# Four field blocks crossed with four others by a second layout, batch on partitions, in a recommendation tower

## The diff under test

Blocks 10 to 13 crossed with blocks 0 to 3 were 16 groups; they leave the list, which then has 112. In their place stand 16 "turned" items, each a block j of 0 to 3 and a quarter t of the samples. TensorE now holds the samples' fields as weights and streams the pairs' matrices, so 128 samples lie on partitions and 16 pairs of 64 numbers along the row. VectorE multiplies by `emb`, the gathered fields of blocks 10 to 13 as they were before the transpose, in an instruction of the same size. The sum over 64 numbers then lies along the row and is made by ScalarE (nine items, 16 copies of 128x64 with an accumulated output each) or by GpSimd (seven items, six additions each, of 512, 256, 128, 64, 32 and 16 outputs a partition). Turned items follow every second group from the start of block 13 on. Near the end TensorE transposes the sums and VectorE adds them to `z_sb`. The order of K's tiles and the places of the weights follow.

```diff
-GROUPS = [(k, j) for k in range(NK) for j in range(k + k % 2)]
+S0 = 10
+NJ = 4
+TURNED = [(j, t) for j in range(NJ) for t in range(BT)]
+GROUPS = [(k, j) for k in range(NK) for j in range(k + k % 2) if k not in range(S0, S0 + 4) or j >= NJ]
 NG = len(GROUPS)
 FIRST_GROUP = [next((g for g, x in enumerate(GROUPS) if x[0] == k), 0) for k in range(NK)]
 NT = 2 * NG
+ITEMS = []
+for g, (k, j) in enumerate(GROUPS):
+    ITEMS += [("group", g)]
+    n = (g - FIRST_GROUP[S0 + 3]) // 2
+    if g % 2 == 1 and 0 <= n < len(TURNED):
+        ITEMS += [("turned", TURNED[n])]
+NI = len(ITEMS)
+ITEM = {x: i for i, x in enumerate(ITEMS)}
+assert NI == NG + len(TURNED)
+ON_POOL = [TURNED[n] for n in (4, 6, 8, 10, 11, 13, 15)]
+ON_ACT = [x for x in TURNED if x not in ON_POOL]
+K_AT = {}
+for what, n in ITEMS:
+    at = n if what == "group" else n[0]
+    if (what, at) not in K_AT:
+        K_AT[what, at] = sum(4 if w == "turned" else 1 for w, _ in K_AT)
+NP = NG + 4 * NJ
...
+FIRST_ITEM = {k: ITEM["group", FIRST_GROUP[k]] for k in range(4, NK)}
 FILLS = [("block", 1)]
-for g, (k, j) in enumerate(GROUPS):
-    FILLS += [("block", n) for n in range(4, NK) if g == FIRST_GROUP[n]]
-    FILLS += [("group", g)]
+for i in range(NI):
+    FILLS += [("block", k) for k in range(4, NK) if i == FIRST_ITEM[k]]
+    FILLS += [("turned z", 0)] if i == NI - 1 else []
+    FILLS += [("item", i)]
...
+def turned_z_row(j, side, f):
+    return 2 + side, 32 * (f // 2) + 32 - 2 * NJ + 2 * j + f % 2
...
-        k_sb = sb("k_sb", [P, NG, P])
+        k_sb = sb("k_sb", [P, NP, P])
...
+        z_turned = rest2[:].rearrange("p i w -> p (i w)").rearrange("p (t s m) -> p t s m", t=BT, s=2)
...
-                    sp.wait_ge(t_made, CHUNK * (q - 1))
+                    sp.wait_ge(t_made, CHUNK * (q - 1) - 4)
...
+                if k == S0:
+                    pool.wait_ge(f_transposed, LOOKED_UP[-1] + 1)
+                    nc.gpsimd.memset(z_turned, 0.0).then_inc(z_turned_zeroed, 1)
...
+            pool.wait_ge(z_turned_zeroed, 1)
+            for n, x in enumerate(ON_POOL):
+                j, t = x
+                pool.wait_ge(p_made, ITEM["turned", x] + 1)
+                tile = turned_tile(x)
+                for at, w in enumerate((32, 16, 8, 4, 2)):
+                    if at > 0:
+                        pool.wait_ge(folded, 5 * n + at)
+                    nc.gpsimd.tensor_tensor(tile[:, :, 0:w], tile[:, :, 0:w], tile[:, :, w:2 * w],
+                                            ALU.add).then_inc(folded, 1)
+                pool.wait_ge(folded, 5 * (n + 1))
+                pairs = tile.rearrange("p (s a b) e -> p s a b e", s=2, a=4)
+                at = 32 - 2 * NJ + 2 * j
+                nc.gpsimd.tensor_tensor(z_turned[:, t, :, :].rearrange("p s (a m) -> p s a m", a=4)[:, :, :, at:at + 2],
+                                        pairs[:, :, :, :, 0], pairs[:, :, :, :, 1], ALU.add).then_inc(turned_on_pool, 1)
...
+            def sum_turned(x):
+                j, t = x
+                act.wait_ge(p_made, ITEM["turned", x] + 1)
+                tile = turned_tile(x)
+                for s in range(2):
+                    for f in range(8):
+                        _, row = turned_z_row(j, s, f)
+                        last = nc.scalar.activation(tile[:, 8 * s + f, :], tile[:, 8 * s + f, :], ACT.Copy,
+                                                    accum_out=z_turned[:, t, s, row:row + 1])
+                last.then_inc(turned_on_act, 1)
...
-            for k in range(NK):
+            for k in range(4):
                 copy_fields(k)
+            for i, (what, n) in enumerate(ITEMS):
+                for k in range(4, NK):
+                    if i == FIRST_ITEM[k]:
+                        copy_fields(k)
+                if what == "turned" and n in ON_ACT:
+                    if n == ON_ACT[0]:
+                        act.wait_ge(z_turned_zeroed, 1)
+                    sum_turned(n)
...
+            def add_turned_z():
+                dve.wait_ge(z_transposed, 1)
+                nc.vector.tensor_tensor(z_sb[:, 2:4, :], t_ps[:, FILL["turned z", 0] % T_SLOTS, :, :], z_sb[:, 2:4, :],
+                                        ALU.add).then_inc(z_turned_added, 1)
...
+            def slot_to_multiply(i):
+                dve.wait_ge(t_made, i + 1)
+                if i >= P_SLOTS:
+                    what, n = ITEMS[i - P_SLOTS]
+                    if what == "group":
+                        dve.wait_ge(summed, n // BATCH_G + 1)
+                    elif n in ON_ACT:
+                        dve.wait_ge(turned_on_act, ON_ACT.index(n) + 1)
+                    else:
+                        dve.wait_ge(turned_on_pool, ON_POOL.index(n) + 1)
+            def multiply_turned(x):
+                j, t = x
+                i = ITEM["turned", x]
+                slot_to_multiply(i)
+                n = GATHERED.index(S0)
+                if x == TURNED[0]:
+                    for block in range(4):
+                        dve.wait_ge(gathered[n + block], 128)
+                fields = emb[:, n:n + 4, t:t + 1, :].rearrange("p c o w -> p o c w").broadcast_to([P, 2, 4, 2 * EMBED])
+                nc.vector.tensor_tensor(prod[:, i % P_SLOTS, :, :].rearrange("p s (c w) -> p s c w", c=4),
+                                        t_ps[:, FILL["item", i] % T_SLOTS, :, :].rearrange("p s (c w) -> p s c w", c=4),
+                                        fields, ALU.mult).then_inc(p_made, 1)
...
+                if i == NI - 1:
+                    add_turned_z()
+                if what == "group":
+                    multiply(n)
+                else:
+                    multiply_turned(n)
...
+            def transpose_turned_z():
+                pe.wait_ge(turned_on_pool, len(ON_POOL))
+                pe.wait_ge(turned_on_act, len(ON_ACT))
+                slot_free(pe, FILL["turned z", 0])
+                for s in range(2):
+                    for t in range(BT):
+                        last = nc.tensor.transpose(t_ps[:, FILL["turned z", 0] % T_SLOTS, s, P * t:P * (t + 1)],
+                                                   z_turned[:, t, s, :], ident[:])
+                last.then_inc(z_transposed, 1)
...
+            def contract_turned(x):
+                j, t = x
+                i = ITEM["turned", x]
+                slot_free(pe, FILL["item", i])
+                at = K_AT["turned", j]
+                if t == 0:
+                    wait_for_k(at, 4)
+                for side in range(2):
+                    half = slice(64 * side, 64 * side + 64)
+                    for a in range(0, P, 32):
+                        last = nc.tensor.matmul(t_ps[a:a + 32, FILL["item", i] % T_SLOTS, side, :],
+                                                feat[half, j, P * t + a:P * t + a + 32],
+                                                k_sb[half, at:at + 4, :].rearrange("p c w -> p (c w)"),
+                                                start=True, stop=True, tile_position=(64 * side, a))
+                last.then_inc(t_made, 1)
...
+            m = 0
+            for i, (what, n) in enumerate(ITEMS):
+                if i == 3:
                     look_up_fields(LOOKED_UP[2], 0, len(STEPS))
                 for k in range(4, NK):
-                    if g == FIRST_GROUP[k]:
+                    if i == FIRST_ITEM[k]:
                         transpose_fields(k)
-                contract(g)
-                m, rest = divmod(g - SUM_LAG, BATCH_G)
-                late = m * BATCH_T % ROUND == 0
-                if rest == BATCH_G - 1 and m >= 0 and not late:
+                if i == NI - 1:
+                    transpose_turned_z()
+                if what == "group":
+                    contract(n)
+                else:
+                    contract_turned(n)
+                late = 1 if m * BATCH_T % ROUND == 0 else 0
+                if ITEM["group", BATCH_G * (m + 1) - 1] <= i - SUM_LAG - late:
                     sum_batch(m)
-                if rest == 0 and m > 0 and (m - 1) * BATCH_T % ROUND == 0:
-                    sum_batch(m - 1)
+                    m += 1
...
-            pe.wait_ge(p_made, NG - 2)
+            pe.wait_ge(p_made, NI - 1)
             for n in (0, 1):
                 sum_h1((0, 1), n)
-            for m in range((NG - 1 - SUM_LAG + 1) // BATCH_G, NG // BATCH_G):
+            for m in range(m, NG // BATCH_G):
                 sum_batch(m)
+            pe.wait_ge(z_turned_added, 1)
...
```

More of the change, by code:

```diff
@@ L38 @@
 NT = 2 * NG
+ITEMS = []
[15 more added lines that the diff above has]
+NP = NG + 4 * NJ
 CHUNK = 8
-NQ = NG // CHUNK
-ZT = 64
-NZ = NT // ZT
+NQ = NP // CHUNK
+NZ = (FIELDS * (FIELDS - 1) // 2 + 16) // P
 BATCH_T = 4
 BATCH_G = BATCH_T // 2
-ZG = ZT // 2
 ROUND = 128
-NR = NT // ROUND
 SHORT = [3, 6, 9, 10, 13, 16]
@@ L168, in dlrm_tower @@
         z_made = sem("z_made")
+        z_turned_zeroed = sem("z_turned_zeroed")
+        folded = sem("folded")
+        turned_on_pool = sem("turned_on_pool")
```

(99 more changed lines are left out.)

## What the kernel has to compute

```python
# 32 fields, 64 numbers each, 512 samples
e = jnp.stack([tbl_0[ids[:, 0]], tbl_1[ids[:, 1]], ..., tbl_31[ids[:, 31]]], axis=1)
p, q = e[:, ROW_IDX], e[:, COL_IDX]              # the 496 pairs (row < col)
z = jnp.einsum('bne,hne,bnh->bn', p, L0_rec_kernel, q)
h = jnp.concatenate([z, dense_ctx], axis=1)
h = jnp.maximum(h @ W_top1 + b_top1, 0.0)        # 512 x 512
h = jnp.maximum(h @ W_top2 + b_top2, 0.0)        # 512 x 256
y = h @ W_top3                                   # 256 x 1
```

## The kernel as it stood

| | before |
|---|---|
| time, median of 3 runs | 227.1 us (227.09 to 227.24) |
| profiled execution, its own time | 226.96 us |
| its span in the profile | 225.2 us |
| PE (TensorE) busy | 219.2 us, 97% |
| DVE (VectorE) busy | 172.9 us, 77% |
| POOL (GpSimd) busy | 102.4 us, 45% |
| ACT (ScalarE) busy | 16.1 us, 7% |
| PE on `contract` (L395), 128 groups | 126.1 us |
| PE on `sum_batch` (L415), 64 batches | 68.1 us |
| DVE on `multiply` (L313), x128 | 151.6 us, mean 1220 ns |
| POOL gathers (L246), x104 | 101.9 us, first start 2.9, last start 135.3 us |
| granted TensorE clock, mean | 0.992 |

### Profiler output for the unedited kernel

The page is one execution under the profiler, slowest core; times in us unless marked ns, Lnnn a source line. Parts: engine busy times, 40 slices in busy tenths (PEclk is TensorE's granted clock), DMA queues, the critical chain, the costliest instruction groups (busy, mean ns, idle before and its releaser), DMA issues.

```text
span 225.2 us, 7228 instructions
## 1 busy us (share of the span) xinstructions
PE 219.2 (97%) x3345; PEld 83.1 (37%) x3345; DVE 172.9 (77%) x169; ACT 16.1 (7%) x24; POOL 102.4 (45%) x109
## 2 busy tenths in 40 slices
PE   7899999999999999999999999999999999999994
PEld 3343533333333333333333444333333333334441
DVE  3998387878798989889899899899899889942111
ACT  3412001110101010100100100000100100000111
POOL 4887777777777777777777771000000000000000
PEclk9699999999999999999999999999999999999999
DMA  5603214141415362626261413030202200000000
GB/s 201 219 17 76 70 30 119 35 119 29 119 32 155 87 185 60 193 51 199 43 213 32 117 34 108 3 96 15 82 16 83 85 14 0 3 3 0 0 0 0
DMA packets 7987, 16.56 MB, mean 74 GB/s; under 512 B 2571, under 2 KB 2703, under 8 KB 7958
## 3 DMA queue, kind: packets, MB, share of 16 engines
q1 hardware_dynamic: 4630, 12.69, 16.6%
q0 software_dynamic: 3328, 3.41, 8.3%
HBM read 16.10 MB, written 0.00 MB: 71 GB/s over the span
## 4 chain that ended last, share of the span: by engine, by line
PE 73%; POOL 18%; issue 5%; DMA 2%; DVE 0%; ACT 0%
PE t_ps L395 40%; PE z_ps L415 21%; POOL emb L246 18%; PE t_ps L445 6%; PE t_ps L464 3%; PE t_ps L378 2%; DMA emb<-tbl,ids_sb 1%; DMA ids_sb<-ids 1%; DVE prod L329 0%; PE z_ps L471 0%; ACT y_sb L272 0%
## 5 line engine op out<-in xcount | busy, mean ns | idle before, releaser
L313 DVE TENSOR_TENSOR prod<-t_ps,feat 128x1024 f32<-128x1024 f32 x128 | 151.6, 1220 | 26.9 <-PE t_ps L395 25.9
L395 PE MATMUL t_ps<-feat,k_sb 64*32 64x512 f32 x2048 | 126.1, 590 | 0.0
L246 POOL DMA_INDIRECT emb<-tbl,ids_sb x104 | 101.9, 980 | 32.5 <-issue 31.4
L415 PE MATMUL z_ps<-prod,ones_at 64*32 64x512 f32 x1024 | 68.1, 589 | 0.0
L395 PEld LDWEIGHTS t_ps<-feat,k_sb 64*32 64x32 f32 x2048 | 38.2, 107 | 65.1 <-issue 63.7
L415 PEld LDWEIGHTS z_ps<-prod,ones_at 64*32 64x32 f32 x1024 | 19.9, 107 | 35.1 <-issue 25.6
L256 ACT ACTIVATE feat<-t_ps 128x512 f32<-128x512 f32 x13 | 7.8, 599 | 145.5 <-PE t_ps L378 132.5
L445 PE MATMUL t_ps<-z_sb,w_sb 128*128 128x512 f32 x32 | 14.3, 599 | 0.0
L378 PEld LDWEIGHTS t_ps<-ident,emb 128*128 128x128 f32 x52 | 5.5, 141 | 11.6 <-issue 9.0
L378 PE MATMUL t_ps<-ident,emb 128*128 128x128 f32 x52 | 8.5, 286 | 1.0 <-DMA emb<-tbl,ids_sb 0.8
L363 PE MATMUL z_ps<-prod,w_sb 128*64 128x512 bf16 x48 | 8.4, 465 | 0.8 <-DVE prod L292 0.8
(11 more groups left out here) (35 smaller groups left out, 40.5 us busy)
## 6 DMA issues: line engine op xcount, KB each, us to landing
k_sb<-k_tiles SPq DMA_DIRECT2D x16, 512.0 KB, 3.7
emb<-tbl,ids_sb POOLq DMA_INDIRECT x104, 2.6
z_sb<-short_tables SPq DMA_DIRECT2D x2, 512.0 KB, 4.8
z_sb<-dense_z SPq DMA_DIRECT2D x4, 256.0 KB
w_sb<-w SPq DMA_DIRECT2D x4, 256.0 KB
w_sb<-short_tables SPq DMA_DIRECT2D x1, 512.0 KB, 3.5
w_sb<-w SPq DMA_DIRECT2D x1, 512.0 KB
ids_sb<-ids SPq DMA_DIRECT2D x1, 64.0 KB, 1.9
```

Source lines behind the costliest of these rows:

```text
L246: pool.indirect_dma_start(emb[:, n, t, EMBED * i:EMBED * (i + 1)], None, tables[f], bass.IndirectOffsetOnAxis(ap=ids_sb[:, t, f:f + 1], ax ...
L313: nc.vector.tensor_tensor(prod[:, g % P_SLOTS, :, :], t_ps[:, FILL["group", g] % T_SLOTS, :, :], row_fields, ALU.mult).then_inc(p_made, 1)
L395: last = nc.tensor.matmul(t_ps[a:a + 32, FILL["group", g] % T_SLOTS, side, :], k_sb[at, g, a:a + 32], feat[at, x, :], start=True, stop=Tru ...
L415: last = nc.tensor.matmul(z_ps[a:a + 32, i, :], ones_at[half, 31 - at:63 - at], prod[half, g % P_SLOTS, side, :], start=(at == 0), stop=(a ...
```

## On the chip

New time over old: 0.9875, so faster.

| | before | after the change |
|---|---|---|
| time, median | 227.09 us (4 runs) | 223.88 us (4 runs, 223.53 to 226.26) |
| ratio to before, 95% interval | | 0.9875 (0.9851 to 0.9900) |
| span of the profiled execution | 225.2 us | 222.0 us |
| PE busy | 219.2 us | 214.0 us |
| ACT busy | 16.1 us | 51.1 us |

The change made the kernel 3.2 us faster by the medians, 1.4%; the ratio with its interval puts it at 1.25% (1.0 to 1.5%). One of the four runs took 226.26 us and the others 223.53 to 223.92; no trace here shows what lengthened it. The forecast was 224.3 us.

What follows compares the result with a forecast made beforehand. TensorE was taken to set the pace, with VectorE the limit while turned items come. From 227.1 us, 5.5 us came off before new waits and 2.7 us for ScalarE's wait were added: 224.3 us, range 220.8 to 232.0.

Steps and rivals of the forecast that it cites:

- eight batches fewer at TensorE's pace: On TensorE: the change removes eight sum batches of 0.86 us each, saving 6.9 us, with its 128 contractions unchanged.
- Transposes of the turned sums: On TensorE: the added transposes cost twice the 0.66 us of a block, 1.3 us.
- ScalarE's copy of block 14 behind four turned sums: On ScalarE: four sums and the copy take 17 us, VectorE wants it after 14.2 us; stall about 2.7 us.
- ScalarE's work on a turned item: On ScalarE: 16 copies of 0.255 us each, 4.1 us an item, while turned items come every 3.5 us.
- an allowance for the accumulated output: On ScalarE: 30 ns, an estimate, added to about 225 ns for each copy of 64 columns.
- the gathers: Before the shortened blocks: gathers should arrive two to three microseconds before those blocks want them.
- the case behind it: On ScalarE: separate accumulation reads, 0.38 us a copy; block 14 waits about 11 us, total 232.5 us; slower had chance 0.38.
- limit the turned stretch: While turned items come: VectorE needs 3.53 us for three items against TensorE's 3.44 us, so VectorE limits.
- the 1.4 us that were to be kept back: In the turned stretch: VectorE's slower pace keeps back 16 x 0.09 us, part of it hiding block transposes.
- The strongest way to a slower kernel: On ScalarE: a separate accumulation read, copies of 0.38 us, 6.1 us an item, total 232.5 us; slower had chance 0.38.
- VectorE's second addition: Near the end: the extra addition fits between VectorE's last multiply and the last sums, 199.95 to 202.24 us.
- GpSimd's seven sums: On GpSimd: its seven come later and are spaced wider than ScalarE's; no wait was charged for them.

## Afterwards

### Why the prediction came out right, and where its steps missed

The main cause of the gain is that TensorE no longer sums the products of 16 groups. TensorE sets the pace, and a batch of sums costs it 0.86 us; with only eight of the 64 batches left out of the kernel before, and nothing turned, the time fell from 227.26 to 220.57 us. The turned items cost TensorE the same 0.86 us as the groups they replace and hand their sums to ScalarE and GpSimd. The prediction took the gain from just this, eight batches fewer at TensorE's pace.

Of those 6.9 us (8 x 0.86) the change kept 3.2. Three things took 1.0, 0.8 and 1.6 us, which leaves 0.2 us unexplained:

- **Transposes of the turned sums.** The prediction took them as twice a block's, 1.3 us; the eight take 1.02 us on the chain of waits. The step is right, the size 0.3 us high.
- **ScalarE's copy of block 14 behind four turned sums.** The prediction named this as the new wait, and it is there: VectorE stood 1.92 us for that copy. The price was put at 2.7 us of the kernel's time and was 0.84 us: with the copy put ahead of the fourth sum, the stretch from block 14's to block 15's transposes fell from 25.64 to 24.80 us. Two terms were too large. ScalarE's work on a turned item was put at 4.1 us and measured 16 x 0.24 = 3.84 us, four times over, which makes VectorE's wait 1.92 us and not 2.7. Of the 4.1 us, 16 x 30 ns were an allowance for the accumulated output that no row stood behind; 0.24 us against the 0.225 us of a plain copy leaves about 15 ns. And the step from VectorE's wait to the end of the kernel failed: the wait was charged whole, though TensorE, which sets the pace, went on meanwhile with work that did not need the copy. It lost 0.79 us around the wait, 0.27 of them idle and the rest because its next two contractions started only as VectorE's multiplies ended (149.08 and 150.20 us). From there on VectorE, which needs 3.40 us for three items where TensorE needs 3.43, did not hold it up again.
- **A later block 8, which the prediction did not see.** It checked the gathers only against the blocks that the change shortens (10 to 13), and there they were in time: no wait for a gather stands at these blocks, also when block 8 is on time again. But the change also starts the loads of K, from the third on, four items earlier. The load of 63.9 us, with those of the dense columns and the first layer's weights behind it, met the last gathers of block 8, and TensorE waited 1.56 us for them, where it did not wait before. With the first nine loads put back to their former place that wait was gone, the DMA engines were 16% busy from 66 to 68 us where they had been 98%, and the kernel took 222.63 us in place of 223.88.

The forecast of 224.3 us stands 0.4 us from the measured 223.88 because two errors cancel: 1.9 us too much for ScalarE (2.7 against 0.84), 1.6 us too little for the gathers. That closeness is luck; the way in which the time moved and its main cause are not.

The chances did not follow the forecast. 224.3 us is 1.2% under the kernel before and the measured time 1.4%, both "same" if that means within 2%, and "same" was given 0.08. Of the rest, 0.38 went to slower; the case behind it was worked out at 232.5 us, which lies outside the stated range of 220.8 to 232.0 us.

Another step missed without harm. VectorE was said to limit the turned stretch at 1.18 us an item, half of a pair's 2.35 us. But in an unbroken run the multiplies overlap: each lasts 1.21 to 1.23 us and the next starts after 1.13 us, three items in 3.40 us, so TensorE with 3.43 us stays the limit, and the 1.4 us that were to be kept back were not. The sum had written them nearly all off against the block transposes, so the total hardly felt it (the prediction took 5.5 us off before ScalarE's wait, where 6.9 - 1.0 = 5.9 us came off). When eight sum batches were left out of the kernel before, six groups with two batches took 6.87 us, which is TensorE's work, 8 x 0.86, without a gap.

The strongest way to a slower kernel was that reading each accumulated output is a step of its own and a copy costs 0.38 us. The step of its own is there; the price, which no row stood behind, is not. The read is an instruction of its own of 0.19 us beside a copy of 0.24 us, 0.43 us by their durations, but the two overlap and a pair comes every 0.24 us. So ScalarE needed 3.84 us for an item, where turned items come every 3.43 us, and four of them in a row made VectorE wait 1.9 us for the copy behind, not 11.

That VectorE's second addition costs nothing held, though it stands ahead of the last multiply and not behind it: it starts at 194.49 us, the multiply ends at 196.84 us and the last sums start at 199.10 us. The chain of waits goes through TensorE alone from 195.47 to 218.36 us. That GpSimd's seven sums would hold nothing up held too: VectorE waits for none of them. With both waits taken away, by the copy's place and the loads' place, the kernel took 221.38 us, 0.8 us more than with the eight batches only left out; the 1.02 us of the turned sums' transposes cover that, and no further cost of the turned layout shows.

### What to carry to other kernels

When one engine sets the pace, price a change by what it removes from that engine, and charge a wait of another engine only with what it takes from the pacing one. Work that needs nothing of the late engine swallows the rest (here 1.1 of 1.9 us). Do not count idle time alone: here 0.27 us were idle and 0.8 us were lost, as the pacing engine first had to go at the other's pace. Read the small edits of a large diff too: four items' earlier start of a load cost half as much as the whole gain kept, through gathers on the same DMA engines, in a stretch that the main change never touches. And where instructions of one kind follow each other, take the distance of their starts, not their durations, as the price.

### What the runs showed of the hardware

ScalarE's copy of 128x64 in SBUF with an accumulated output is two instructions of 0.24 and 0.19 us that overlap, and a pair comes every 0.24 us; the kernel before had no row for it.

GpSimd's additions of two inputs took 1284 ns for 512 outputs a partition and 219 ns for 16, which is (1284 - 219) / 496 = 2.15 ns an output. The Trainium skill, GPSIMD Engine Reference, section "Elementwise — side-by-side cycle accounting", puts an addition of two inputs at about 2.6 cycles an element, at 1.2 GHz 2.2 ns as an estimate: this trace agrees with it.

VectorE's multiplies have a mean of 1218 ns, before it was 1220 ns. One of them ran from 156.90 us for 1.21 us while GpSimd added in SBUF from 154.80 to 158.18 us, so GpSimd's additions did not lengthen it. The Trainium skill, SBUF — State Buffer, section "SBUF: two separate sides", says that GpSimd and VectorE exclude each other only where VectorE reads two inputs from SBUF, beside a GpSimd operation that reads SBUF, or runs in a two-port mode; these multiplies read one from PSUM and one from SBUF, and the trace agrees.
